# Filler matmuls before or behind a wait: the last batch's sparse query features in a four-layer network on one core

### What is the reference?

```python
def _focus(x, focusing_factor):
    x = jnp.abs(jnp.where(x >= 0, x, LEAKY_SLOPE * x)) + EPS
    nrm = x.mean(axis=-1, keepdims=True)
    return jax.nn.softmax(jnp.log(x) * focusing_factor, axis=-1) * nrm
...
q = q @ Wq.T
k = k @ Wk.T
v = v @ Wv.T
q = _focus(q, focusing_factor)
k = _focus(k, focusing_factor)
qh, kh, vh = (_to_heads(q), _to_heads(k), _to_heads(v))
qh = _topk_sparsify(qh)      # keeps the 11 largest of the 16 entries of a head
kh = _topk_sparsify(kh)
...
z_inv = jnp.einsum('bnd,bd->bn', qh, k_mean) + EPS
kv = jnp.einsum('bnc,bnd->bcd', kh / sqrt_l, vh / sqrt_l)
y = jnp.einsum('bnc,bcd->bnd', qh, kv) / z_inv[..., None]
...
return y @ Wp.T
```

### What does the change do?

For the query features, the call of `transposed` is written out in place, and the wait moves: the 90 fillers of the last batch are issued before TensorE waits for `sparse_ready[1]` and not after it. The room in the PSUM bank is taken before the fillers as it was. Number, operands and destination of the fillers and of the transposes stay. In the other three batches `idle` is 0, there are no fillers, and the wait merely stands behind the wait for the bank.

```diff
--- before.py
+++ after.py
@@ -917,8 +917,14 @@
                 for i in range(2):
                     token_major((b, "q4", i), next(banks), i, xnT[1], W2(b, 0, 0, 512, 2))
                 yield "qt"
-                pe.wait_ge(sparse_ready[1], b + 1)
-                transposed(b, "QT4", lambda t, h: ym[1][:, t, h * P:(h + 1) * P], banks, 90 * idle)
+                for h in range(2):
+                    o = room((b, "QT4", h), next(banks))
+                    if h == 0:
+                        keep_clock(o, 90 * idle)
+                        pe.wait_ge(sparse_ready[1], b + 1)
+                    for t in range(NT):
+                        ins = T.transpose(o[:, tok(t)], ym[1][:, t, h * P:(h + 1) * P], ident)
+                    full(ins, (b, "QT4", h))
                 yield "y"
                 in_sbuf(pe, (b, "KV4"))
                 both_taken(b, "QT4")
```

### What does the profiler show before the change?

How to read it: one execution, slowest core, us unless ns; L and a number is a source line. 1 busy time by engine, 2 the same in 40 slices (tenths; PEclk the granted TensorE clock), 3 DMA queues, 4 the chain that set the end, 5 groups by cost and what they waited for, 6 DMA issues and landing times.

```text
span 1828.1 us, 25735 instructions
## 1 busy us (share of the span) xinstructions
PE 1603.3 (88%) x8588; PEld 1060.0 (58%) x8588; DVE 1098.8 (60%) x4708; ACT 519.7 (28%) x1143; POOL 205.3 (11%) x335
## 2 busy tenths in 40 slices
PE   7988987899998898899998897989999794859778
PEld 3555554577666564567666564557666562547444
DVE  4765678655567767655657768555657875222343
ACT  2325113233352213234352212223262211012220
POOL 2010110201200101110300101010300100011000
PEclk9999998789998998889999898789999897879899
DMA  7000110256111021056210111056300000058000
GB/s 310 2 24 18 49 58 24 74 174 195 67 53 35 26 86 35 32 190 212 76 52 17 44 64 58 1 176 204 117 18 36 29 1 29 1 183 275 32 18 12
DMA packets 41890, 142.05 MB, mean 78 GB/s; under 512 B 4768, under 2 KB 20128, under 8 KB 39328
## 3 DMA queue, kind: packets, MB, share of 16 engines
q1 hardware_dynamic: 38688, 132.01, 21.5%
q0 software_dynamic: 3072, 8.39, 1.4%
HBM read 124.26 MB, written 16.12 MB: 77 GB/s over the span
## 4 chain that ended last, share of the span: by engine, by line
PE 67%; DVE 18%; issue 5%; DMA 3%; POOL 3%; ACT 3%; SPq 0%; DVEq 0%; POOLq 0%; ACTq 0%
PE ps L515 38%; PE ps L669 3%; PE ps L521 3%; PE ps L603 3%; PE ps L618 3%; PE ps L692 2%; DVE two L1808 2%; DVE small L1694 2%; PE ps L807 2%; PE ps L652 1%; PE ps L530 1%; PE ps L879 1%; PE ps L546 1%; POOL slots_in L1386 1%; DVE two L1800 1%
## 5 line engine op out<-in xcount | busy, mean ns | idle before, releaser
L515 PE MATMUL ps<-xnT,ring 128*128 128x512 f32 x576 | 265.9, 615 | 2.3 <-DVE xnT L1688 1.0
L515 PEld LDWEIGHTS ps<-xnT,ring 128*128 128x128 f32 x576 | 111.6, 198 | 134.9 <-issue 132.4
L1481 ACT ACTIVATE one<-ps,small 128x288 f32<-128x288 f32 (+2 forms) x256 | 104.9, 459 | 251.5 <-DVE small L1867 248.5
L515 PE MATMUL ps<-ring,two 128*128 128x256 f32 x688 | 172.6, 393 | 3.8 <-issue 2.2
L515 PE MATMUL ps<-two,ring 128*128 128x128 f32 (+1 forms) x1024 | 159.3, 311 | 10.5 <-ACT two L1414 5.4
L515 PEld LDWEIGHTS ps<-two,ring 128*128 128x128 f32 x1024 | 131.7, 202 | 32.0 <-issue 29.8
L515 PEld LDWEIGHTS ps<-ring,two 128*128 128x128 f32 x688 | 129.3, 197 | 28.4 <-issue 10.9
L1414 ACT ACTIVATE two<-ps 128x256 f32<-128x256 f32 (+1 forms) x184 | 80.1, 457 | 204.0 <-PE ps L546 74.8
L1867 DVE CUSTOM_DVE_ANT_0 ps<-ps,constb 128x288 f32<-128x288 f32 (+2 forms) x256 | 99.6, 431 | 33.8 <-PE ps L603 19.9
L1892 DVE COPY one<-ps 128x512 f32<-128x512 f32 (+1 forms) x144 | 85.9, 597 | 48.2 <-PE ps L618 44.0
L1288 POOL TENSOR_SCALAR small<-small 128x4 f32<-128x4 f32 x44 | 12.6, 286 | 890.8 <-DVE small L1697 890.8
(11 more groups left out here) (307 smaller groups left out, 2766.7 us busy)
## 6 DMA issues: line engine op xcount, KB each, us to landing
ring<-in_experts SPq DMA_DIRECT2D x60, 768.0 KB, 4.6
ring<-in_first SPq DMA_DIRECT2D x16, 1024.0 KB, 4.8
ring<-in_second SPq DMA_DIRECT2D x16, 768.0 KB, 4.7
ring<-in_first SPq DMA_DIRECT2D x12, 768.0 KB, 4.2
ring<-in_wint SPq DMA_DIRECT2D x12, 768.0 KB, 4.3
two<-slots_in SPq DMA_DIRECT2D x12, 640.0 KB, 5.9
slots_out<-two SPq DMA_DIRECT2D x60, 128.0 KB, 4.5
ring<-in_second SPq DMA_DIRECT2D x8, 512.0 KB
```

The costliest lines, as they stand in the source:

```text
L515: ins = T.matmul(out_, lhs(k), rhs(k), start=start and k == ks[0], stop=stop and k == ks[-1])
L1481: taken(A(probs[:, slot_of(u), j, 0:WIN[qt]], psb((b, "S", u, j))[:, 0:WIN[qt]], ACT.Exp, bias=nm[:, u % 2, j:j + 1], scale=-1.0), (b, "S" ...
```

### What were the times without the change?

| | |
|---|---|
| median of 3 runs | 1824.56 us (1824.32 to 1830.58) |
| the profiled execution, its own time | 1829.84 us |
| its span in the profile | 1828.1 us |
| TensorE matmul (PE) busy | 1603.3 us, 88% |
| VectorE (DVE) busy | 1098.8 us, 60% |
| ScalarE (ACT) busy | 519.7 us, 28% |
| line 521, the fillers | 85.4 us, 356 matmuls |
| mean granted TensorE clock | 0.929 of full speed |

### Faster or slower?

New time over old: 0.9905, so faster.

The changed kernel took 1808.22 us (median of 11 runs, 1805.77 to 1817.99), and the kernel before 1826.69 us in runs beside it (1818.33 to 1831.56). The ratio is 0.9905, with a 95% interval of 0.9884 to 0.9925: 18.5 us faster, between about 14 and 21 us. The profiled executions have spans of 1828.1 us before and 1805.8 us after.

A forecast was written before the change was run, and what follows sets the result against it. TensorE was taken to set the end of the last batch's query focus, with 90 fillers on the path. Taking 21.1 us off it, less 1.5 us for the clock, leaves a 19.6 us gain: 1805 us, between 1801 and 1811.

The forecast's parts named there:

- Step 1: Last batch's query focus: the 90 fillers lie whole on the path; transposes start at about 1551.4, not 1572.5, 21.1 us sooner.
- Step 2: TensorE's wait for the sparse features: 90 fillers need about 20.3 us and end near 1546.1, some 5 us before the features.
- Step 3: Query focus: it should not slow beside the fillers; VectorE's maxima last 158 ns at the median, 178 ns at most.
- the way to a slower kernel: Query focus: fillers disturb VectorE and ScalarE until its 25.4 us double, giving about 1829 us; chance of slower 0.01.
- Step 4: Transposes and products behind them: transposes may begin at half clock, their 1.04 us doubling; 1.5 us taken back in all.
- The sum: Whole kernel: 21.1 us off the path, with 1.5 us for the clock, leaves a gain of 19.6 us.

### Why was the prediction right?

**The main cause.** The kernel became 18.5 us faster (ratio 0.9905, 0.9884 to 0.9925) because 90 filler matmuls, whose results nobody reads, no longer stood between the arrival of the last batch's sparse query features and the transposes that need them. They took 21.27 us there, while TensorE had been idle for 25.54 us just ahead of them. Two runs show that their position is the cause: with half of them put back behind the wait the kernel took 1819.0 us, and with none at all it took 1805.1 us, no slower than the 1808.2 us with all of them in front.

**Step 1: the fillers lie whole on the path, and without them there the transposes will start 21.1 us sooner.** Right to the tenth. From the start of the query products to the transposes it was 50.34 us before and 29.23 us after, 21.11 us less. What ends that stretch now is VectorE's last copy of the focus, which is the bound that the idle time of the kernel before had already shown.

**Step 2: the fillers fit into the wait.** Right: at full clock they took 19.59 us (20.3 us was estimated) and ended 6.1 us before the features. With 180 of them in front, the transposes came 13.1 us later than with 90, since the surplus stuck out behind the features.

**Step 3: TensorE's work beside the focus does not slow VectorE and ScalarE.** This was the way to a slower kernel, and it did not happen: VectorE was busy for 19.84 us in the focus before, after, and with no fillers, and ScalarE for 6.39 us with 90 fillers in front as with none. VectorE's last copy of the focus began about 28.5 us after the start of the query products in all three, and with 180 fillers in front too. By the program the fillers read constants and write a PSUM bank that no other engine reads at that time; whether that is why they disturb nothing was not tested.

**Step 4: about 1.5 us are given back by the clock.** The forecast was that the clock would fall in the idle time that is left, so that the transposes and the products behind them would run slower. The mechanism holds and the size was nearly right, but the place was only half right. In the 6.1 us of idle time left, the granted clock fell from 1.00 to 0.50 (1.2 GHz), and the transposes took 1.97 us where they had taken 1.04 us. The forecast put the idle time at about 5 us and took it that the clock stays at 1.00 for about 5 us, as in the kernel before. With two figures so alike, it was a guess that the transposes would meet the half clock; they did, since the gap was longer and the clock fell sooner (its mean over the first five idle microseconds was 0.72). The stretch from the transposes to the rank products, which number the tokens of each expert some 32 us later, grew from 32.17 to 34.22 us, by 2.05 us. With 115 fillers in front, which left 0.72 us of idle time, the clock was at 1.00 and the stretch was 32.24 us, so the loss is one of clock. Where it was forecast, from the transposes over the products behind them to the next transposes, 1.4 us were lost (6.78 us before, 8.22 us after). But 0.8 us came straight back: those next transposes ran at full clock (1.07 us) and had run at half clock before (1.94 us), so that up to the output projection only 0.6 us remained (9.45 us before, 10.07 us after). The projection's products themselves were about as fast as before. Another 1.5 us were lost some 24 us behind the transposes, in the gate and up products of the next feed-forward (8.55 us before, 10.01 us after): there the clock was at 0.50 over at least their first 5.5 us, while in the kernel before it rose between 1.7 and 3.7 us into them (a mean of 0.70 there). Without fillers the same stretch took 34.06 us, with its loss in another place, the output projection (6.74 us, before 5.46 us). That the start at half clock moves the later falls of the clock is what these runs suggest; how it does so was not isolated.

The Trainium skill, "TensorE: Matmul & The Clock Gate", section "What's actually happening", says that the array is held at 1.2 GHz by default and that activity releases it to 2.4 GHz. The traces agree: 0.50 after the idle time of 6.1 us, 1.00 after the gap of 0.72 us, and in the kernel before a rise from 0.50 back to 1.00 while the fillers ran.

**The sum.** 21.1 us less 2.05 us is 19.1 us, against the 19.6 us that were forecast and the 18.5 us of the medians. The forecast of 1805 us was counted from 1824.56 us, the median of three runs; eleven runs gave 1826.69 us, which is 2.1 of the 3.2 us by which 1808.22 us lies above it. The 22.3 us between the two profiled spans is no better measure: the start of the query products differs by 1.3 us and the part behind the rank products by 2.0 us, and parts of the program that were left alone vary by over 5 us from execution to execution. One thing was not run by itself: in the other three batches, which have no fillers, the change swaps two waits with no work between them. There is little room for a gain from it: in the changed kernel and in four more with another number or place of fillers, the median gained between 0.6 us less and 2.8 us more than the stretch from the query products to the rank products did, 0.6 us more in the mean.

### What carries over to other kernels?

Work that only keeps an engine busy belongs in front of a wait, where it fills time that is lost anyway; behind the wait each piece of it is on the path at its full duration, and so is what outlasts the wait (180 in front came 13.1 us later than 90). Look for it in a trace as a long idle time that ends in a group of instructions nobody waits for by name: the gain, before what the clock takes back, is the smaller of the idle time and the group's duration, here the 21.1 us by which the transposes moved up. Then ask whether the fillers are worth having: here, 90 in front did as well as none, because they ended 6.1 us before the features and the clock fell; 115 held it, for only 2 us in the stretch behind, too little for the medians to show.

### What did the runs show of the hardware?

It was not expected that the half clock would last so differently long at the start of a burst of the same fillers. After 25.5 us of idle time, in the kernel before, the clock was on its way back between 1554 and 1555 (a mean of 0.59), 2.6 to 3.6 us after the burst began, and at 1.00 from 1555 on. After 15.8 us, with 45 fillers in front and 45 behind the wait, it was still at 0.50 over the stretch from 2.1 to 4.1 us after the burst began, and the mean of the next 2 us was 0.64. In the kernel before, the 90 fillers took 1.7 us longer than 90 at full clock (21.27 against 19.59 us), and in the other the 45 behind the wait took 2.7 us longer than the 45 in front of it (12.59 against 9.88 us, 44 of each in the record). So the cost of starting at half clock differed by about a microsecond between these two executions, and a sum should carry it as a range. What sets the difference was not tested.
